# Normalising stages with four buffers, and a projection's weights loaded in two parts

### Which function is being tuned?

```python
def _layernorm(x, axis=-1, eps=1e-05):
    m = jnp.mean(x, axis=axis, keepdims=True)
    v = jnp.var(x, axis=axis, keepdims=True)
    return (x - m) / jnp.sqrt(v + eps)

def attn_layer(x, Wqkv, qs, ksc, Wo):
    b, n, _ = x.shape
    qkv = x @ Wqkv
    q, k, v = jnp.split(qkv, 3, -1)
    ...
    q = l2norm(q) * qs
    k = l2norm(k) * ksc
    ...
    out = local_attention(q, k, v)
    out = out.transpose(0, 2, 1, 3).reshape(b, n, INNER)
    return out @ Wo
```

### Which lines change?

The normalising stages get four buffers of each tile, and their loops are unrolled. Means and centred values run three groups ahead, squares two; the logarithm is written to the tile of the exponential. In local attention one load of the projection weights becomes two with a semaphore each: columns 0 to 511 when the keys' projection of the cell's last round is done, columns 512 to 767 when its values' projection is. TensorE waits for the second part ahead of the values' projection.

```diff
+    BUF = 4
     with Stage(nc, name) as s:
-        xc, sq, lnv, rstd = (s.sb(n, [128, GT]) for n in ("xc", "sq", "lnv", "rstd"))
-        mean_ps, var_ps = s.ps("mean", [128, GT]), s.ps("var", [128, GT])
+        xc, sq, rstd = (s.sb(n, [128, BUF, GT]) for n in ("xc", "sq", "rstd"))
+        mean_ps, var_ps = s.ps("mean", [128, BUF, GT]), s.ps("var", [128, BUF, GT])
...
         @block.tensor
         def _(pe):
-            with pe.Fori(0, NG) as g:
-                pe.wait_ge(centred, START + g)
-                pe.matmul(mean_ps[:, :], R["mean_w"][:, :], x[:, at_group(g)], start=True, stop=True).then_inc(mean_done, 1)
...
+            for g in range(3):
+                mean(g)
+            for g in range(NG):
+                variance(g)
+                if g + 3 < NG:
+                    mean(g + 3)
...
+            def log(g):
                 act.wait_ge(var_done, START + g + 1)
-                act.activation(lnv[:, :], var_ps[:, :], ACT.Ln, bias=R["eps"][:, :]).then_inc(ln_done, 1)
+                if g >= BUF:
+                    act.wait_ge(normed, START + g - BUF + 1)
+                act.activation(rstd[:, g % BUF, :], var_ps[:, g % BUF, :], ACT.Ln, bias=R["eps"][:, :]).then_inc(ln_done, 1)
+
+            def root(g):
                 act.wait_ge(ln_done, START + g + 1)
-                act.wait_ge(normed, START + g)
-                act.activation(rstd[:, :], lnv[:, :], ACT.Exp, scale=-0.5).then_inc(rstd_done, 1)
+                act.activation(rstd[:, g % BUF, :], rstd[:, g % BUF, :], ACT.Exp, scale=-0.5).then_inc(rstd_done, 1)
+
+            square(0)
+            square(1)
+            for g in range(NG):
+                log(g)
+                if g + 2 < NG:
+                    square(g + 2)
+                root(g)
...
+            for g in range(3):
+                centre(g)
+            for g in range(NG):
+                normalise(g)
+                if g + 3 < NG:
+                    centre(g + 3)
...
-            def load_p(cell):
+            def load_p(cell, part, loaded):
                 off = sp.snap(cell * (128 * 768))
-                sp.dma_start(wp[:, :], W["wp"][bass.ds(off, 128 * 768)].rearrange("(p c) -> p c", p=128)).then_inc(sem["w_loaded"], 16)
+                cell_w = W["wp"][bass.ds(off, 128 * 768)].rearrange("(p c) -> p c", p=128)
+                sp.dma_start(wp[:, part], cell_w[:, part]).then_inc(loaded, 16)
...
                     with sp.Fori(1, NG - 1) as g:
                         lay_values(first + g)
+                    sp.wait_ge(sem["k_done"], START + first + NG)
+                    load_p(d * NC + c + 1, slice(0, 512), sem["w_loaded"])
                     sp.wait_ge(sem["v_done"], START + first + NG)
-                    load_p(d * NC + c + 1)
+                    load_p(d * NC + c + 1, slice(512, 768), sem["wv_loaded"])
                     lay_values(first + NG - 1)
...
                     if not b:
                         pe.wait_ge(sem["ln_ready"], START + u + 1)
+                    pe.wait_ge(sem["wv_loaded"], START + 16 * (d * NC + (0 if isinstance(m, int) else m >> 3) + 1))
                     project_v(u)
```

More of the change, by code:

```diff
@@ L105, in norm_stage, with mean, variance @@
         x, xn = (R["xn"], R["xn"]) if again else (R["x"], R["xn"])
+        of = lambda g: slice(g * GT, (g + 1) * GT)
         @block.tensor
         def _(pe):
-            with pe.Fori(0, NG) as g:
-                pe.wait_ge(centred, START + g)
-                pe.matmul(mean_ps[:, :], R["mean_w"][:, :], x[:, at_group(g)], start=True, stop=True).then_inc(mean_done, 1)
-                pe.wait_ge(squared, START + g + 1)
-                pe.matmul(var_ps[:, :], R["mean_w"][:, :], sq[:, :], start=True, stop=True).then_inc(var_done, 1)
+            def mean(g):
+                if g >= BUF:
+                    pe.wait_ge(centred, START + g - BUF + 1)
+                pe.matmul(mean_ps[:, g % BUF, :], R["mean_w"][:, :], x[:, of(g)], start=True, stop=True).then_inc(mean_done, 1)
+            def variance(g):
+                pe.wait_ge(squared, START + g + 1)
+                if g >= BUF:
+                    pe.wait_ge(ln_done, START + g - BUF + 1)
+                pe.matmul(var_ps[:, g % BUF, :], R["mean_w"][:, :], sq[:, g % BUF, :], start=True, stop=True).then_inc(var_done, 1)
+            for g in range(3):
[4 more added lines that the diff above has]
+                    mean(g + 3)
         @block.scalar
@@ L117, in _, with square @@
             act.preload_act_table_set(LN_EXP)
-            with act.Fori(0, NG) as g:
+            def square(g):
                 act.wait_ge(centred, START + g + 1)
-                act.activation(sq[:, :], xc[:, :], ACT.Square).then_inc(squared, 1)
+                if g >= BUF:
+                    act.wait_ge(var_done, START + g - BUF + 1)
+                act.activation(sq[:, g % BUF, :], xc[:, g % BUF, :], ACT.Square).then_inc(squared, 1)
+            def log(g):
                 act.wait_ge(var_done, START + g + 1)
-                act.activation(lnv[:, :], var_ps[:, :], ACT.Ln, bias=R["eps"][:, :]).then_inc(ln_done, 1)
+                if g >= BUF:
+                    act.wait_ge(normed, START + g - BUF + 1)
+                act.activation(rstd[:, g % BUF, :], var_ps[:, g % BUF, :], ACT.Ln, bias=R["eps"][:, :]).then_inc(ln_done, 1)
@@ L127, in _, with centre @@
         @block.vector
         def _(ve):
-            with ve.Fori(0, NG) as g:
+            def centre(g):
                 ve.wait_ge(mean_done, START + g + 1)
-                ve.wait_ge(normed, START + g)
-                ve.tensor_tensor(xc[:, :], x[:, at_group(g)], mean_ps[:, :], ALU.subtract).then_inc(centred, 1)
-                ve.wait_ge(rstd_done, START + g + 1)
-                ve.tensor_tensor(xn[:, at_group(g)], xc[:, :], rstd[:, :], ALU.mult).then_inc(normed, 1)
+                if g >= BUF:
+                    ve.wait_ge(normed, START + g - BUF + 1)
+                    ve.wait_ge(squared, START + g - BUF + 1)
+                ve.tensor_tensor(xc[:, g % BUF, :], x[:, of(g)], mean_ps[:, g % BUF, :], ALU.subtract).then_inc(centred, 1)
@@ L138, in attn8_stage, with normalise @@
+            def normalise(g):
+                ve.wait_ge(rstd_done, START + g + 1)
+                ve.tensor_tensor(xn[:, of(g)], xc[:, g % BUF, :], rstd[:, g % BUF, :], ALU.mult).then_inc(normed, 1)
+            for g in range(3):
[4 more added lines that the diff above has]
+                    centre(g + 3)
 def attn8_stage(nc, R, name, W, scale, affine=False, rope=False, project=False, residual=False):
@@ L1217, in local_stage @@
         sem = named(s, [
-            "loaded", "zeroed", "w_loaded", "wo_loaded", "mlp_w", "tab_ready", "xs_ready", "xv_ready", "q_done", "k_done",
+            "loaded", "zeroed", "w_loaded", "wv_loaded", "wo_loaded", "mlp_w", "tab_ready", "xs_ready", "xv_ready", "q_done", "k_done",
             "sqq_ready", "sqk_ready", "qm_ready", "km_ready", "qa_ready", "ka_ready", "ssq_done", "ln_ready", "rn_ready",
@@ L1270, in lay_values @@
                                      vs[src, 0:4:4 // blocks, slot, :, :]).then_inc(sem["vw_loaded"], 16)
-            load_p(0)
+            load_p(0, slice(0, 512), sem["w_loaded"])
+            load_p(0, slice(512, 768), sem["wv_loaded"])
             with sp.Fori(0, DEPTH) as d:
@@ L1284, in _ @@
                         lay_values(first + g)
+                    sp.wait_ge(sem["k_done"], START + first + NG)
+                    load_p(d * NC + c + 1, slice(0, 512), sem["w_loaded"])
                     sp.wait_ge(sem["v_done"], START + first + NG)
-                    load_p(d * NC + c + 1)
+                    load_p(d * NC + c + 1, slice(512, 768), sem["wv_loaded"])
                     lay_values(first + NG - 1)
             sp.wait_ge(sem["w_loaded"], START + (DEPTH * NC + 1) * 16)
+            sp.wait_ge(sem["wv_loaded"], START + (DEPTH * NC + 1) * 16)
             sp.wait_ge(sem["wo_loaded"], START + DEPTH * NC * 16)
```

### Where does the old version spend its time?

How to read it: one execution, slowest core, us unless ns; L and a number is a source line. 1 busy time by engine, 2 the same in 40 slices (tenths; PEclk the granted TensorE clock), 3 DMA queues, 4 the chain that set the end, 5 groups by cost and what they waited for, 6 DMA issues and landing times. The chain is left out here.

```text
span 7926.6 us, 245448 instructions
## 1 busy us (share of the span) xinstructions
PE 6645.9 (84%) x104074; PEld 3957.7 (50%) x104074; DVE 4195.6 (53%) x6555; ACT 3136.5 (40%) x5611; POOL 1481.7 (19%) x1195
## 2 busy tenths in 40 slices
PE   7997997777699889979988997998899677598676
PEld 3444664444466456636645663665566222255222
DVE  3443112544466556637645663665566377244677
ACT  4554333222344434444443444444344355222333
POOL 1322000111233123313312330331233000000111
PEclk9998998666799989989998998999899878799777
DMA  0000000000022112202211220221122000000000
GB/s 24 0 0 21 0 0 4 0 0 0 25 60 63 33 47 64 63 23 58 65 33 47 64 61 24 59 61 38 47 61 63 10 0 0 21 0 0 8 0 11
DMA packets 415674, 229.41 MB, mean 29 GB/s; under 512 B 35097, under 2 KB 408481, under 8 KB 414761
## 3 DMA queue, kind: packets, MB, share of 16 engines
q1 hardware_dynamic: 415536, 227.35, 11.4%
HBM read 33.43 MB, written 2.10 MB: 4 GB/s over the span
## 5 line engine op out<-in xcount | busy, mean ns | idle before, releaser
L1635 DVE TENSOR_TENSOR ffn_mn<-ffn_s_ps,ffn_tab 128x1024 f32<-128x1024 f32 x768 | 888.0, 1218 | 279.5 <-ACT ffn_sq L1496 279.5
L1602 POOL TENSOR_TENSOR ffn_qr<-ffn_mn 128x512 f32<-128x512 f32 x384 | 479.8, 1271 | 2302.5 <-PE ffn_s_ps L1335 2266.3
L1301 PE MATMUL ffn_s_ps<-ffn_xs,ffn_wp 128*128 (+1 forms) x1536 | 767.8, 646 | 122.9 <-ACT ffn_xs L1483 63.9
L1335 PE MATMUL ffn_s_ps<-ffn_kr,ffn_qr 32*32 32x64 f32 x49152 | 604.8, 230 | 64.4 <-issue 64.3
L1502 ACT ACTIVATE ffn_ot<-ffn_st_ps 128x512 f32<-128x512 f32 x384 | 210.9, 595 | 1099.8 <-PE ffn_st_ps L1358 1099.8
L389 ACT ACTIVATE attn_e<-attn_st_ps 128x512 f32<-128x512 f32 x768 | 416.8, 594 | 518.1 <-PE attn_st_ps L309 515.4
L1335 PEld LDWEIGHTS ffn_s_ps<-ffn_kr,ffn_qr 32*32 32x32 f32 x49152 | 542.8, 105 | 136.2 <-issue 114.9
L1653 DVE TENSOR_REDUCE ffn_mx<-ffn_s_ps 128x16 f32<-128x1024 f32 x192 | 235.2, 1225 | 589.4 <-PE ffn_s_ps L1335 589.4
L1301 PEld LDWEIGHTS ffn_s_ps<-ffn_xs,ffn_wp 128*128 128x128 f32 x1536 | 297.4, 204 | 499.9 <-issue 464.6
L1496 ACT ACTIVATE ffn_sq<-ffn_s_ps 128x1024 f32<-128x1024 f32 x384 | 393.0, 1026 | 323.2 <-PE ffn_s_ps L1301 323.0
L992 PE MATMUL ffn_h_ps<-ffn_xs,ffn_w 128*128 128x512 f32 x1024 | 484.7, 621 | 33.2 <-ACT ffn_xs L1033 24.8
(11 more groups left out here) (263 smaller groups left out, 11589.1 us busy)
## 6 DMA issues: line engine op xcount, KB each, us to landing
ffn_vw<-ffn_vs SPq DMA_DIRECT2D x1152, 130.0 KB
ffn_vw<-ffn_vs SPq DMA_DIRECT2D x384, 65.0 KB
ffn_vw<-ffn_vs SPq DMA_DIRECT2D x384, 32.5 KB
ffn_wp<-f_wp SPq DMA_DIRECT2D x25, 384.0 KB, 3.1
ffn_w<-f_w SPq DMA_DIRECT2D x3, 2048.0 KB
ffn_wm<-f_wm SPq DMA_DIRECT2D x6, 580.5 KB, 3.7
ffn_wo<-f_wo SPq DMA_DIRECT2D x24, 128.0 KB, 2.0
x_res<-x_t SPq DMA_DIRECT2D x1, 2048.0 KB
```

The source lines that it names most:

```text
L1301: mm = pe.matmul(s_ps[:, 2 * a + z, :], w_qk[:, a, z, :], xs[:, at_group(g)], start=True, stop=True)
L1335: mm = pe.matmul(s_ps[32 * i:32 * i + 32, j, at:at + 64], qr[rows, z, b * SEQ + 32 * w:b * SEQ + 32 * w + 32], kr[rows, z, b, 32 * w:32 * ...
L1602: add = pool.tensor_tensor(dst, two(mn[:, a, 0, z, :]), two(mn[:, a, 1, 1 - z, :]), ALU.add)
L1635: op = ve.tensor_tensor(both(mn[:, a, k, :, :]), both(s_ps[:, 2 * a:2 * a + 2, :]), tab[:, a, k, :, :].unsqueeze(2).to_broadcast([128, 2, ...
```

### How fast was the old version?

| what | us |
|---|---|
| median of 3 runs (7922.92 to 7936.29) | 7923.15 |
| the profiled execution, its span | 7928.43, 7926.6 |
| PE busy | 6645.9 (84%) |
| DVE busy, ACT busy | 4195.6 (53%), 3136.5 (40%) |
| first normalising stage: first matmul starts, last normalise starts (0.69 long) | 12.95, 57.57 |
| PE waiting for the projection weights (DMA `ffn_wp`), 18 waits | 59.0 |
| one such wait, and the projection of queries and keys behind it | 3.26, 5.31 |
| the same projection one round earlier, with no wait | 3.70 |

### What was predicted before the run?

Normalising stages were taken as latency-bound, and local attention's PE as waiting 59.0 us for weights. Savings of 85 us there and 10 plus perhaps 5 here sum to 100: 7823 us; predicted 7822, between 7785 and 7856.

### Faster or slower?

Change in run time: -1.6%.

The changed kernel takes 7796.71 us (median of 4 runs, 7791.92 to 7805.14) against 7923.07 us before: ratio 0.9838, 95% interval 0.9826 to 0.9851, or 126 us (1.6%) less. Forecast were 7822 us, between 7785 and 7856.

What follows compares the result with a forecast made beforehand.

Steps and rivals of the forecast that it cites:

- serial chain: Normalising stages before: latency-bound, each group runs from mean to normalise before the next group's centre, about 5.3 us a group.
- the ring: Normalising stages after: normalise, centre, square, exponential in the new instruction order set the period, about 2.95 us a group.
- the rival explanation: Normalising stages, rival from a follow-up: loop arithmetic was most of the gain; stage under 32 us, kernel under 7860; no chance given.
- 17 us a stage: Normalising stages: saving counted for each, out of up to 18.8 us; 85 us in five.
- The start: Normalising stage up to the first normalise: 8.9 us, with three means on a TensorE coming from idle at lower clock.
- the last two groups: End of a normalising stage: two turns without centre and square, 1.5 us each.
- The sum of 26.5 us: New length of a normalising stage: start of 8.9 us, five turns of 2.95, two of 1.5.
- the earlier permission to load: Local attention, queries' and keys' weights: load starts not much earlier, as the issuing engine is still busy with value copies.
- The new wait ahead of the values' projection: Local attention, TensorE: the wait for the second weight part sits behind eight transposes and should hide.
- 0.55 us a wait: Local attention, 18 weight waits: loading 256 instead of 384 KB takes about 2.55 instead of 3.1 us; 10 us in all.
- The 5 us added: Local attention: perhaps 5 us more from shorter TensorE pauses and so less time at the low clock.
- The other side: Whole kernel: exposed wait arithmetic costs 58 us, low clock limits normalising stages to 50 saved: 7931 us; slower given 0.015.

### Why the prediction came near, and which terms were mis-sized

**The main cause.** The 126 us come mostly from overlapping the groups in the five normalising stages: with that part alone the kernel took 7804 us, 119 us less than the 7923 before; with the weights in two parts alone it took 7907, 16 us less. The two sum to 135 us, the joint change gave 126; the intervals of the parts, about 13 and 8 us either way, cover the difference. Between the two traced executions, which are 136.5 us apart, the five stages lose 113.6 us (229.8 to 116.2) and the local attention 24.4 (4189.2 to 4164.8). Forecast were 101 us; the gap to the 126 lies in the normalising stages.

**Normalising, the mechanism.** Forecast was that a serial chain of about 5.3 us a group becomes a ring (normalise, centre, square, exponential) whose length sets the period. That held: the period is 2.50 us in every stage, and when centre was put ahead of normalise, which opens the ring and changes nothing else in the stage, it fell to 1.72 us and the first stage from 23.7 to 19.2. Writing out the loop with one buffer, the rival explanation, left the five stages at 222.2 us of 229.8 and gave 11 us in the whole kernel. The other rival, that TensorE's higher clock did it, falls as the main cause: the period is 2.50 us in a stage with a granted clock of 0.79 as in one with 0.87, the ring holds no matmul, and before, a group took 4.9 us even with its matmuls at full speed.

**Normalising, the size: the term that missed.** I counted 17 us a stage, 85 in five; measured are 113.6 in five, 21.6 in the first (45.3 to 23.7) and 23.0 in the fifth (46.2 to 23.2). The term of the ring, "about 2.95 us a group", was 0.45 too long, 2.25 us in five groups. I had carried over the distances between instructions of the loop before. There the centre waits for the normalise just ahead of it on VectorE, 0.83 us from start to start. With four buffers it waits for the normalise of a group earlier, which is long done, and follows after 0.61 us. On ScalarE the exponential follows the square, for which it does not wait, after 0.53 us, where I had set the square's whole 0.63. That such a wait makes the difference is inferred, as no run has four buffers and this wait; it fits that in the loop written out with one buffer the centre still came 0.80 us after the normalise that it waits for, and the exponential 0.72 us after the logarithm that it waits for. Exponential to normalise became 0.64 us instead of 0.75; the written-out loop alone gave 0.66, so this link is shorter for another reason.

The other terms were smaller. The start was set at 8.9 us and measured 8.05 in the first stage (first matmul at 12.80, first normalise at 20.85), 6.9 to 7.5 in the others; the last two groups were set at 1.5 us and took 1.24, in two cases 1.76. The sum of 26.5 us left out the last normalise itself, 0.69 us, which the 45.3 includes: by its own terms the stage was 27.3 us and the saving 18.0, not 18.8. The cut to 17 us a stage had no row behind it. And the other four stages, which I had taken to be like the first, took 45.7 to 46.8 us before.

The Trainium skill, "VectorE: DVE Perf Modes", section "Two Vector instructions with no wait between them", says that a held instruction starts only when every earlier Vector instruction has finished, and it makes holding depend on the group of 32 partitions at which operands start. Here all operands start at partition 0, so by that rule the centre is not held. The trace agrees: it starts 0.61 us after a normalise that lasts 0.69.

**The weights, the mechanism.** Forecast was that the earlier permission to load does not count, because SyncE is still issuing value copies when either permission is given, and that only the size, 256 KB instead of 384, shortens the wait. That held: in the changed kernel the values' projection, the later permission, ended at 2201.1 us and the copies were issued until 2201.55; and with the load of the queries' and keys' part made to wait for the values' projection the 18 waits are 51.6 us, against 51.1 in the changed kernel and 59.0 with the weights whole. The new wait ahead of the values' projection does not show: all 18 waits for weights are at the projection of queries and keys.

**The weights, the size.** It came near: 0.55 us a wait was forecast, 0.44 measured ((59.0 - 51.1) / 18), since 256 KB landed in 2.7 us and not 2.55. The 5 us added, without a row, for a shorter time at the lower clock were about 8: behind the shorter waits the projection takes 5.1 to 5.3 us instead of 5.5 to 5.7. Forecast were 15 us in all, measured 16 with the part alone, interval 8 to 23. That the sum fits so well is partly luck: one of its terms was too large and the other too small, and the traces show a further 10 us in the local attention that nothing here explains.

The Trainium skill, "DMA: Bandwidth & Descriptors", section "Anatomy of one DMA — SWDGE (gpsimd) path", gives a DMA that GpSimd issues a fixed part of about 2.0 us beside a part that goes by its size. The runs here, of DMAs that SyncE issues, agree in kind: 128 KB of output weights landed in 2.0 us, 256 KB in 2.7, 384 KB in 3.1, so cutting a third of the bytes saved 0.4 us.

**The other side.** That the register arithmetic of the new wait ahead of the values' projection would cost 0.3 us in each of 192 rounds, a figure with no row behind it, did not come about: an ordinary round takes 16.6 us before and after, and the kernel with the two parts alone is faster, not slower. That TensorE at its lower clock would hold the normalising stages to 10 us saved each did not come about either: they saved 22.7 on average, and the granted clock of the fifth stage rose from 0.65 to 0.87.

### What carries over to other kernels?

When a serial chain is turned into a pipeline, take the instructions in program order on each engine and look for the ring that remains; it sets the period, and one changed order may open it (2.50 to 1.72 us here). Take its links without the waits that the new buffers do away with: where an instruction waited for the one just ahead of it on the same engine, it started some 0.2 us later (0.80 against 0.61 us on VectorE, 0.72 against 0.53 on ScalarE). Before moving a load's permission earlier, look at what the issuing engine is doing at that moment; here it was busy with value copies until after the old permission, and only fewer bytes helped.

### What did the runs show of the hardware that I had not expected?

A few tenths of a microsecond in the length of a pause show in what TensorE loses behind it. Behind waits of 3.0 to 4.0 us (weights whole, 54 waits in three traces) the next projection took over 6 us 17 times; behind waits of 2.7 to 3.1 us (two parts, 54 waits in three traces) 3 times. Otherwise it mostly took 5.1 to 5.4 us in both, where 3.70 is its time without a pause. Single waits scatter: one of 3.12 us cost nothing.

The clock enters a serial chain and not the ring. Before, a group of a normalising stage took 4.9 us with its matmuls at full speed and 5.8 to 5.9 at the lower clock, and how many groups fell to which differed between traces of the same code: 45.3 us in one, 46.6 in another for the first stage. With four buffers the period was 2.50 us in stages with a granted clock from 0.79 to 0.88. The Trainium skill, "TensorE: Matmul & The Clock Gate", section "What's actually happening", says that the throttled clock is the default and that activity releases it. The trace agrees: as the same 32 passes of the fifth stage moved closer together, from 46.2 us to 23.2 and, with the ring open, to 19.0, the granted clock rose from 0.65 to 0.87 and 0.91.
